# P times V of layer 0: one burst of eight key blocks per group in place of two bursts of four

**Profiler page.** The page is one execution under the profiler, slowest core; times in us unless marked ns, Lnnn a source line. Parts: engine busy times, 40 slices in busy tenths (PEclk is TensorE's granted clock), DMA queues, the critical chain, the costliest instruction groups (busy, mean ns, idle before and its releaser), DMA issues.

```text
span 3634.9 us, 48536 instructions
## 1 busy us (share of the span) xinstructions
PE 3429.4 (94%) x17228; PEld 2557.7 (70%) x17228; DVE 1955.7 (54%) x2856; ACT 1517.9 (42%) x2357; POOL 477.8 (13%) x384
## 2 busy tenths in 40 slices
PE   8998999989999899998999989999899998999988
PEld 6665886658866588665886658766687666876667
DVE  4675336753467534664346744467344663456634
ACT  2654226532365314652146622466124651255512
POOL 0122001220022100221002200022000230002200
PEclk8999999989999899998999989999999998999989
DMA  8223023230232302222022220322203222033211
GB/s 314 47 59 105 1 77 60 48 102 6 71 62 48 100 12 66 64 53 93 15 74 56 53 90 15 86 44 56 87 17 89 56 42 84 25 82 59 42 81 53
DMA packets 149664, 235.75 MB, mean 65 GB/s; under 512 B 83601, under 2 KB 96145, under 8 KB 140689
## 3 DMA queue, kind: packets, MB, share of 16 engines
q1 hardware_dynamic: 149392, 232.22, 23.9%
HBM read 165.83 MB, written 30.70 MB: 54 GB/s over the span
## 4 chain that ended last, share of the span: by engine, by line
PE 72%; issue 16%; DVE 7%; ACT 2%; POOL 1%; DMA 0%; DVEq 0%; ACTq 0%; POOLq 0%; SPq 0%
PE sps L455 17%; PE ops L430 16%; PE ops L512 11%; PE sps L489 11%; PE tps L499 10%; PE sps L430 4%; DVE nmax L947 2%; DVE pt L961 1%; PE tps L430 1%; PE sps L417 1%; DVE bst L859 1%; DVE p_even L953 1%; ACT otmp L708 1%; PE tps L410 1%; ACT pr L685 0%
## 5 line engine op out<-in xcount | busy, mean ns | idle before, releaser
L685 ACT ACTIVATE pr<-sps,nmax 128x1024 f32<-128x1024 f32 x576 | 643.1, 1116 | 610.5 <-DVE nmax L1109 311.3
L947 DVE TENSOR_REDUCE nmax<-sps 128x1 f32<-128x1024 f32 x512 | 624.3, 1219 | 299.4 <-PE sps L489 292.5
L499 PE MATMUL tps<-idn,pr 128*128 128x128 f32 x4608 | 608.0, 273 | 16.9 <-DVE p_even L953 12.6
L499 PEld LDWEIGHTS tps<-idn,pr 128*128 128x128 f32 x4608 | 534.2, 140 | 112.3 <-DVE p_even L953 20.4
L430 PE MATMUL sps<-kq,xn 128*128 128x512 f32 x1536 | 362.8, 393 | 0.0
L455 PE MATMUL sps<-pt,xn 128*128 128x512 f32 x1536 | 351.0, 389 | 0.0
L455 PEld LDWEIGHTS sps<-pt,xn 128*128 128x128 f32 x1536 | 288.2, 188 | 60.3 <-DVE kq L924 0.6
L430 PEld LDWEIGHTS sps<-kq,xn 128*128 128x128 f32 x1536 | 284.8, 188 | 57.4
L430 PE MATMUL ops<-xn,wqk 128*128 128x512 f32 x1152 | 292.0, 400 | 10.3 <-DVE kb L924 10.3
L489 PE MATMUL sps<-kq 128*128 128x512 f32 x1024 | 287.4, 402 | 10.9 <-ACT pr L685 9.2
L489 PE MATMUL sps<-kb,qb 128*128 128x512 f32 x1024 | 293.4, 408 | 0.0
(11 more groups left out here) (119 smaller groups left out, 3647.4 us busy)
## 6 DMA issues: line engine op xcount, KB each, us to landing
rb<-inverse_sums SPq DMA_DIRECT2D x144, 256.0 KB, 4.8
wqk<-wqk_split SPq DMA_DIRECT2D x32, 1024.0 KB, 6.8
pt<-m_split SPq DMA_DIRECT2D x16, 2048.0 KB, 12.7
xin<-in_x SPq DMA_DIRECT2D x9, 2048.0 KB, 7.7
kq<-kq SPq DMA_DIRECT2D x64, 256.0 KB, 4.0
kb<-kb SPq DMA_DIRECT2D x64, 256.0 KB, 4.0
wp<-wp_split SPq DMA_DIRECT2D x32, 512.0 KB, 7.3
out_x<-y SPq DMA_DIRECT2D x64, 256.0 KB, 2.0
```

Source lines behind the costliest of these rows:

```text
L499: last = nc.tensor.transpose(tps[h][:, j * P:(j + 1) * P], pr[:, i % 2, (4 * h + j) * P:(4 * h + j + 1) * P], idn[:])
L685: nc.scalar.activation(pr[:, i % 2, :], sps[unit[0]][:], ACT.Exp, bias=nmax[:, i % 4:i % 4 + 1], accum_out=rsum[:, i // GRP % 2, i % GRP:i ...
L947: op.tensor_reduce(out=nmax[:, i % 4:i % 4 + 1], in_=src[:], axis=AX.X, op=ALU.max, negate=True).then_inc(maxed, 1)
```

**Timings so far.**

- median of 3 runs: 3638.89 us (3637.23 to 3644.45)
- the profiled execution's own time: 3636.66 us
- its span: 3634.9 us
- TensorE busy: 3429.4 us, 94%
- VectorE busy: 1955.7 us, 54%
- ScalarE busy: 1517.9 us, 42%
- GpSimd busy: 477.8 us, 13%
- chain that ended last: PE 72%, issue 16%, DVE 7%, ACT 2%
- mean granted TensorE clock: 0.975

**Task.**

```python
x_norm = group_norm(x, gamma, beta)
qkv = jnp.einsum('bchw,oc->bohw', x_norm, w_qkv) + b_qkv[None, :, None, None]
q, k, v = jnp.split(qkv, 3, axis=1)            # each reshaped to (B, 8, 64, 1024)
attn = jnp.einsum('bhcn,bhcm->bhnm', q, k) * hd ** (-0.5)
attn = jax.nn.softmax(attn, axis=-1)
out = jnp.einsum('bhnm,bhcm->bhcn', attn, v)   # P times V
out = out.reshape(B, C, H, W)
proj = jnp.einsum('bchw,oc->bohw', out, w_proj) + b_proj[None, :, None, None]
return x + proj
```

**Change tried.** All eight key blocks of P times V of group g-1 now stand behind the second unit of group g (`u % 4 == 1`), on TensorE. `move` and `joined` of group g-1 now come at `u % 4 == 2` of group g, ahead of the row maximum of unit u+2; before, they came at the first unit of group g+1. The last group but one is thus moved and joined inside the loop, and only the last one behind it.

```diff
 # TensorE
                     transposes(b * T_BATCH + u, att(b, u), u)
-                    if u >= GRP and u % 2 == 1:
-                        pv0(b, u // GRP - 1, u % GRP // 2)
+                    if u >= GRP and u % GRP == 1:
+                        pv0(b, u // GRP - 1, 0)
+                        pv0(b, u // GRP - 1, 1)
                     if fill_of(u) is not None:
                         fill(b, u)
 # ScalarE
-                    if u >= 2 * GRP and u % GRP == 0:
-                        move(b, u // GRP - 2)
+                    if u >= GRP and u % GRP == 2:
+                        move(b, u // GRP - 1)
                     p_out(tn + u, u, u // GRP % 2)
                     if u + 2 < UNITS:
                         exp(u + 2, m + u + 2, att(b, u + 2), tn + u + 1)
-                move(b, GROUPS0 - 2)
                 move(b, GROUPS0 - 1)
 # VectorE
-                    if u >= 2 * GRP and u % GRP == 0:
-                        joined(b, u // GRP - 2)
+                    if u >= GRP and u % GRP == 2:
+                        joined(b, u // GRP - 1)
                     if u + 2 < UNITS:
                         row_max(att(b, u + 2), m + u + 2, u + 2)
...
-                joined(b, GROUPS0 - 2)
                 joined(b, GROUPS0 - 1)
```

**Effect.** Change in run time: +1.8%.

| | before | changed |
|---|---|---|
| median | 3639.55 us (4 runs, 3637.23 to 3644.45) | 3706.08 us (4 runs, 3698.36 to 3708.41) |
| ratio to the kernel before | | 1.0177, 95% interval 1.0159 to 1.0196 |
| span of the profiled execution | 3634.9 us | 3696.6 us |
| TensorE busy | 3429.4 us | 3424.5 us |
| mean granted TensorE clock | 0.975 | 0.969 |

A forecast was written before the change was run, and what follows sets the result against it. TensorE was taken to set the pace: 3639 us, less 40 for single bursts, plus 8 for groups without fills, plus 12 for the earlier `joined`, gives 3619 us, range 3598 to 3645 us.

The forecast's parts named there:

- TensorE sets the pace where the change acts: Layer 0: a unit without P times V takes 1.84 us between scores starts, neighbours slightly less, so TensorE is hardly idle.
- One burst in place of two: Per group on TensorE: two bursts cost 4.08 us, one 3.75 us; 0.33 us saved in 15 groups of 8 entries, 40 us.
- the 0.15 us: Given back in each of seven groups without fills, where three units follow one another without P times V; 8 us in all.
- The earlier add waits for the inverse sums: Pair 0: `joined` waits for `normalized` of the group before, up to 5 us VectorE stall; 1.5 us per entry, 12 us.
- 15 groups in each entry have the gain: All groups but the last, already one burst, in each of 8 batch entries save 0.33 us: 40 us.
- The way named for the other side: Inverse sums late in two groups of every entry, TensorE losing about 6 us each: 48 us, 3647 us; slower had chance 0.16.

The follow-up runs named there:

- the first four kernels: The changed kernel with q/k fills' low part behind the copy, two `osum` buffers, `move` and `joined` back, or the first two together: 3803.48, 3721.81, 3764.64, 3760.93 us.

**Why the prediction was wrong.**

The prediction was 3619 us and faster; measured were 3706 us and a ratio of 1.018. The main cause is that the change took work away from the places in which TensorE had to be kept busy. (A unit is one head and 128 queries, four units are a group, and a fill is a projection to q or k of the next pair of heads, done on TensorE behind a unit.) With P times V in two half blocks, one stood behind the fourth unit of each group, next to VectorE's and ScalarE's work on a finished q or k fill. Without it TensorE waits 1.23 us for the copy of P out of PSUM at five places of every batch entry, 40 waits and 49.3 us in the trace. Net of what the groups behind them gain, this cost 29 us, and the same loss of cover in the last group 14 us. It was measured by taking the burst back in the groups with such fills and in the last group (and giving the sum of the output halves, `osum`, a second buffer): the former went from 17.9 to the 16.97 and 16.79 us that they took before, the last one from 7.80 to 6.04 us, and layer 0 from 223.65 us per batch entry, with the second buffer alone, to 218.27 us. The second cause, 31 us, is the earlier add of the output halves (`joined`), which waits for GpSimd and the inverse sums; with the second buffer alone all disturbed groups were gone (223.6 to 223.8 us in every batch entry, against up to 233.7), and the ratio was 1.0104. With the burst taken back in those places and the second buffer together the ratio fell from 1.018 to 1.001.

Point by point:

- "TensorE sets the pace where the change acts, with hardly an idle moment" held as a description of the kernel before, and was taken for a property of TensorE. It was one of the spacing: TensorE had no idle moment because a half block stood in every second unit.
- "One burst in place of two saves 0.33 us per group, less 0.15 us where three units follow one another without it" was of the right size where nothing else acts: in pair 3 groups went from 11.77, 11.47 and 11.34 us to 11.58, 11.22 and 11.24 us. With the burst in the nine groups without q and k fills ahead of the last one, layer 0 gained 15 us in all, and the sum had 24 less 8 us there. (Two slips in it changed little. Six groups have no fills and not seven, which makes 7 us and not 8; and the "64-row form" is a weight load of 64 columns, 128x64 in the rows.) But this gain never reached the total: that kernel lost 19 us behind the loops again (288.5 against 269.5 us), as the end of a batch entry waits for the inverse sums' trip to DRAM and back.
- The step that failed: the 0.15 us was allowed for the groups without fills only, and the groups with fills were booked as pure gain. They are where ScalarE (1.39 us) and VectorE (1.53 us) have extra work ahead of the row maximum (1.23 us). They cost 1.0 us each, of which a third comes back in the groups behind them, instead of giving 0.33 us: 29 us lost over five groups in eight entries, where the sum had a gain of 13 us. That is 42 of the 87 us by which the prediction was out.
- "The earlier add waits for the inverse sums, 1.5 us per batch entry in pair 0, 12 us in all" had the right mechanism and less than half the size: 31 us. In pair 0 it came to 12 us in the profiled run, but in two of the eight entries and not 1.5 us in each, so that this sum came out is luck. The rest, 18 us there, comes in pair 3, the last pair of heads (up to 6 us in a group), where groups are shortest and the trip of the inverse sums is as long as elsewhere. A part of it is the clock: where TensorE stood still for 5.42 us, the granted clock was 0.50 for 6 to 7 us, and had been 1.00 throughout layer 0 before.
- "15 groups in each entry have the gain" was wrong for the last one. Its second half block used to stand behind the last copy of P, in the time in which the inverse sums of the last group travel. It now stands ahead of them: 1.76 us more in the loop, and no less behind it (271.1 us against 269.5 us over eight entries). That is 14 us lost, where the sum had 3 us gained: 17 us more, beside 42 us for the fills and 19 us for the add.
- The way named for the other side, inverse sums late in every batch entry with 48 us lost, 3647 us, left out the 8 us of its own sum (3655 us with them). Its mechanism came, at 31 us in half of the entries; the larger loss, in the groups with fills and the last one, was not seen.

Two further runs bound the main cause. With the move and the add back in their old place and the burst kept, the kernel was slower still (ratio 1.0219): every group without fills took 12.8 to 12.9 us in place of 11.2 to 11.6 us, as now these two made the copy late by 1.3 us. So it is not the fill as such: other extra work of VectorE in a unit without P times V beside it is paid by TensorE too. With the low part of the fill moved behind the copy (and the second buffer), the waits for the copy fell from 50.8 to 11.0 us, those for the bank of the fills rose from 10.4 to 70.1 us, and the kernel was slower (ratio 1.0213). Writing zeros in place of VectorE's low part, which made two instructions 0.27 us shorter each, took 0.5 us off 24 of the 40 waits and 0.2 us off the other 16. So VectorE's part counts in full in the former; how much of what is left of the 1.23 us is VectorE's and how much ScalarE's, which comes first, stays open.

The inverse sums set the second cost, and the end of layer 0 too. They are 128 x 4 values of 4 bytes, stored transposed. From the issue of the store to the issue of the read that waits for it, the traces have 8.8 us in the median before and 8.6 us changed. The Trainium skill says in "DMA: Bandwidth & Descriptors", section "Rules for kernel authors", that a DMA whose last dimension is not contiguous becomes one descriptor per element. By that rule, the trace agrees: 144 such stores would be 144 x 512 = 73,728 small packets, and the profile of the kernel before counts 83,601 packets under 512 B in all.

**What to carry to other kernels.**

- A full engine in a profile may be full because of how its work is spaced. Before moving work of the busiest engine, look for each piece at what the others do in the meantime, and above all at the units with extra work; the average of a group doesn't show it.
- Time the groups one by one before and after. Here a table of sixteen groups told three effects apart (fills, `joined`, the last group) that the total and the waits mix. Read neighbours together: 0.9 us that the group at unit 4 lost, the group at unit 8 gained.
- Work that stands in the shadow of a DMA trip at the end of a stage can cost nothing there. Moved ahead of that trip's start, a half block of 1.87 us cost 1.76 us here. For the same reason 15 us gained in the loops were lost again behind them.

**What the runs showed of the hardware.**

- The trip of 2 KB of inverse sums differed between sets of runs: the kernel before took 3683 us beside the first four kernels and 3637 to 3640 us beside the others, and store to read was 9.75 to 10.8 us in the median of those four kernels, against 8.5 to 8.8 us elsewhere. Undisturbed groups on the engines took the same time to 0.05 us in all sets. The chip is noted as number 14 both in the set with 3683 us and in one with 3639 us, so what made the difference is open. The kernel before was not profiled in the slow set, so that its 44 us are the trips is likely but not shown.
- Sixteen matmuls of the 64-column form in one run took 3.58 us from start to the next form, two runs of eight 1.87 us each: an interruption costs 0.16 us, with another 0.17 us of issue ahead of the run.
- Where TensorE stood still for 5.42 us, the granted clock went from 1.00 to 0.50 (1.2 of 2.4 GHz) and stayed there for 6 to 7 us; four transposes took 1.12 us in place of 0.60 us. The 1.23 us waits left it at 1.00: undisturbed batch entries have five of them in layer 0 and a granted clock of 1.00 from unit 0 to 63.
